# A residual sum moved from VectorE to TensorE and ScalarE in a fused state-space and mixture-of-experts layer

**Profile.** One profiled execution on the slowest core, in us unless ns is written; L12 is line 12 of the kernel. 1 busy time (PEld: TensorE's weight loads), 2 busy tenths in 40 slices (PEclk: granted clock), 3 DMA queues, 4 the chain that ended last, 5 costly groups with the idle time before them and its releaser, 6 DMA issues.

```text
span 158.9 us, 3147 instructions
## 1 busy us (share of the span) xinstructions
PE 142.8 (90%) x968; PEld 115.5 (73%) x968; DVE 92.8 (58%) x245; ACT 72.5 (46%) x158; POOL 72.4 (46%) x78
## 2 busy tenths in 40 slices
PE   1889899899979997999899899999999999999930
PEld 1754556666656566665756799999999999999920
DVE  0898899999999999996966122131312213131320
ACT  3038899885562647242432263434344343434300
POOL 7633000200068007822747704874636456488760
PEclk9999999999999999999999999999999999999996
DMA  4999999999961001162167799999989989891210
GB/s 137 261 334 266 275 286 253 284 237 197 368 216 37 21 26 57 34 85 66 38 173 228 166 249 326 229 250 295 261 209 268 209 245 231 227 240 28 20 17 0
DMA packets 24943, 29.19 MB, mean 184 GB/s; under 512 B 2125, under 2 KB 20818, under 8 KB 24928
## 3 DMA queue, kind: packets, MB, share of 16 engines
q1 hardware_dynamic: 19184, 25.57, 58.4%
q0 software_dynamic: 5552, 3.19, 13.7%
q10 hardware_dynamic: 192, 0.24, 0.6%
HBM read 17.10 MB, written 12.46 MB: 186 GB/s over the span
## 4 chain that ended last, share of the span: by engine, by line
PE 49%; issue 23%; POOL 10%; DVE 6%; ACT 5%; DMA 2%; POOLq 1%; DVEq 0%; ACTq 0%
PE bank L741 25%; PE bank L752 12%; POOL sorted_rows L287 6%; PE bank L661 3%; PE bank L648 2%; PE bank L649 2%; DMA xt<-x_in 2%; POOL rstd L279 2%; PE bank L735 1%; ACT r_abs L381 1%; DVE st L804 1%; PE bank L543 1%; POOL out L294 1%; POOLq L49 1%; ACT L350 1%
## 5 line engine op out<-in xcount | busy, mean ns | idle before, releaser
L741 PE MATMUL bank<-xT,w_up 128*128 128x128 f32 x352 | 45.1, 275 | 0.0
L741 PEld LDWEIGHTS bank<-xT,w_up 128*128 128x128 f32 x352 | 42.7, 192 | 0.0
L1068 DVE TENSOR_TENSOR hT<-sil,bank 128x512 f32<-128x512 f32 x22 | 15.1, 688 | 45.9 <-PE bank L741 45.9
L338 POOL DMA_INDIRECT out<-ys,xs x19 | 29.7, 1561 | 24.5 <-DMA xs<-sorted_rows 16.4
L279 POOL TENSOR_TENSOR rstd<-vpe,minus_half 128x4 f32<-128x4 f32 x4 | 4.2, 1046 | 43.6 <-DVE vpe L915 43.6
L752 PE MATMUL bank<-w_down,hT 128*128 x176 | 23.3, 276 | 0.0
L752 PEld LDWEIGHTS bank<-w_down,hT 128*128 128x128 f32 x176 | 21.4, 192 | 0.2 <-issue 0.2
L287 POOL DMA_INDIRECT sorted_rows<-pay,pos_i x16 | 18.2, 1138 | 6.2 <-issue 4.3
L419 ACT ACTIVATE sil<-bank 128x512 f32<-128x512 f32 x16 | 9.6, 597 | 24.6 <-PE bank L649 24.6
L501 ACT ACTIVATE sil<-bank 128x512 f32<-128x512 f32 x22 | 13.1, 597 | 14.4 <-PE bank L741 14.4
L661 PEld LDWEIGHTS bank<-w_e,hT 128*128 128x128 f32 x128 | 15.8, 191 | 4.5 <-DVE hT L986 3.6
(11 more groups left out here) (145 smaller groups left out, 197.0 us busy)
## 6 DMA issues: line engine op xcount, KB each, us to landing
w_up<-w_ff_in SPq DMA_DIRECT2D x22, 512.0 KB, 4.5
sorted_rows<-zrow SPq DMA_DIRECT2D x1, 7670.0 KB, 37.4
w_down<-w_ff_in SPq DMA_DIRECT2D x1, 1792.0 KB, 41.0
xs<-sorted_rows SPq DMA_DIRECT2D x22, 65.0 KB, 3.6
xt<-x_in SPq DMA_DIRECT2D x4, 256.0 KB, 4.5
out<-xt SPq DMA_DIRECT2D x4, 256.0 KB, 4.0
out<-y POOLq DMA_DIRECT2D x4, 256.0 KB, 8.2
w_e<-w_ff_in SPq DMA_DIRECT2D x1, 768.0 KB, 6.6
```

The source lines that it names most:

```text
L338: pool.indirect_dma_start(out, token(t), ys[:, t, :], None, bounds_check=TOKENS - 1, oob_is_err=False, compute_op=ALU.add).then_inc(added, 16)
L741: last = mm(bank[2 * q + m][:, k * P:(k + 1) * P], w_up[:, n, at:at + P], xT[:, q, :], start=True, stop=True)
L1068: dve.tensor_tensor(hT[:, q, :], sil[:, q, :], bank[2 * q + 1][:], ALU.mult).then_inc(dh, 1)
```

**Timings so far.**

| | before |
|---|---|
| time, median of 3 runs | 161.06 us (160.77 to 161.92) |
| time of the profiled execution / its span | 160.6 us / 158.9 us |
| PE busy, share of the span | 142.8 us, 90% |
| DVE busy | 92.8 us, 58% |
| ACT busy | 72.5 us, 46% |
| POOL busy | 72.4 us, 46% |
| granted TensorE clock, mean | 0.991 |
| 60 to 70 us: DVE / PE / ACT / POOL busy | 9.58 / 9.19 / 5.38 / 7.53 us of 10 |
| 100 to 159 us: PE / DVE busy | 52.49 / 14.12 us of 59 |

**Computes.**

```python
y = retrieved @ W_out + b_out + D * x          # x here is _layernorm(x)
...
x = x + _L0_attn_ref(_layernorm(x, axis=-1), ...)
x = x + _L0_ffn_ref(_layernorm(x, axis=-1), ...)
```

**Patch.** For batches 1 to 3 the sum is formed as for batch 0: TensorE adds x in the bank with a matmul against the identity, VectorE reads the statistics and the rows from the bank, and ScalarE copies the sum to x2 for its store, after the normalised rows have been read. The skip parts move behind `hidden0(b, 0)`, since the bank is now held until ScalarE's copy.

```diff
+X_ON_PE = (0, 1, 2, 3)
...
             def keep_sum(b):
 
-                act.wait_ge(xn2_done, 1)
+                act.wait_ge(xn2_done, b + 1)
                 act.activation(tiles(x2, b).rearrange("p j d -> p (j d)"), bank[SUM_BANK][:], ACT.Copy).then_inc(x2_done, 1)
...
             for b in range(1, BATCH):
                 keep_norm(b)
+                keep_sum(b)
...
             skip_part(1)
+            add_x(1)
             for b in range(1, BATCH):
                 ranks(b - 1)
                 down0(b - 1, 0)
...
                 out_proj(b)
                 down0(b - 1, 1)
                 hidden0(b - 1, 3)
-                if b + 1 < BATCH:
-                    skip_part(b + 1)
                 down0(b - 1, 2)
                 turn2(b)
                 down0(b - 1, 3)
...
                 hidden0(b, 0)
                 if b == 1:
                     project_b(BATCH - 1)
+                if b + 1 < BATCH:
+                    skip_part(b + 1)
+                    add_x(b + 1)
                 if b == BATCH - 1:
                     ranks(b)
                 hidden0(b, 1)
...
             def residual(b):
 
                 dve.wait_ge(y_mm, b + 1)
-                if b == 0:
-                    summed = bank[SUM_BANK][:].rearrange("p (j d) -> p j d", j=TB)
+                if b in X_ON_PE:
+                    summed_rows = bank[SUM_BANK][:].rearrange("p (j d) -> p j d", j=TB)
                     for j in range(TB):
-                        last = dve.bn_stats(st2[:, j:j + 1, :], summed[:, j:j + 1, :])
+                        last = dve.bn_stats(st2[:, j:j + 1, :], summed_rows[:, j:j + 1, :])
...
-                    normed = x2[:, b * TB + j, :] if b else bank[SUM_BANK][:, j * DIM:(j + 1) * DIM]
+                    normed = bank[SUM_BANK][:, j * DIM:(j + 1) * DIM] if b in X_ON_PE else x2[:, b * TB + j, :]
```

**Estimate beforehand.** VectorE is nearly always busy, but TensorE's projection holds up its last addition. Batch 1 gains 0.68 us, batches 2 and 3 lose 0.47 and 0.78: 0.57 us lost, less about 0.2, giving 161.4 us, range 160.0 to 162.7.

**After the run.** Run time went up by 0.89%.

The change made the kernel slower: 162.39 us (162.25 to 162.65, median of 4 runs) against 161.01 us before (160.77 to 161.92), a ratio of 1.0089 with a 95% interval of 1.0067 to 1.0111. The profiled execution took 162.25 us, its span is 160.2 us (before: 160.6 and 158.9 us).

What follows compares the result with a forecast made beforehand.

Steps and rivals of the forecast that it cites:

- the 2 us of three additions: Batches 1 to 3: three VectorE additions of 0.68 us, gained only if VectorE alone set the pace; forecast said it does not.
- Batch 2 loses 0.47 us: Batch 2: TensorE's projection 1.46 us later, less 0.31 us of slack and 0.68 us saved on VectorE.
- batch 3 loses 0.78 us: Batch 3: no slack, so TensorE's projection 1.46 us later, less 0.68 us saved on VectorE.
- the 0.2 us that the forecast took off: Skip transposes ahead of the projection: 0.60 us is an upper bound as they pipeline with neighbours; about 0.2 us off the loss.
- Batch 1 gains 0.68 us: Batch 1: the dropped VectorE addition counts in full, 0.68 us, as VectorE reaches it without a wait.
- the strongest way to slower: Batch 1's matmul also delays its projection, losing the first gain: 162.8 us; chance of slower by over 1% 0.24.
- ScalarE's copies cost nothing: ScalarE's copies of the sums come while it would wait for TensorE, so they add no time.

**Why the prediction was right in its mechanism and too low in its size.**

The kernel took 162.39 us, 1.38 us more than before; forecast were 161.4 us and a range of 160.0 to 162.7 us. The time fell inside the range, but the loss is more than three times the 0.4 us that was forecast. The main cause of the measured outcome is TensorE's new work ahead of the output projection: the skip transposes (four a batch, which put the skip part into the bank) and the matmul that adds x stand there, and VectorE waits for the projection. TensorE's half alone (the skip parts moved and a matmul of zeros added to the kernel before) made it 2.5 us slower, 163.5 us against 161.0 us. Dropping VectorE's additions gave most of that back, and the reads from PSUM took some of this again. Times by batch below run from one turn of the rows (TensorE's transposes of the normalised rows, once a batch) to the next; over batches 1 to 3 they add up to 45.22 us before and 46.52 us after.

**That the kernel would not gain the 2 us of three additions: right, and for the reason given.** The forecast read one wait of 0.67 us ahead of the last addition as the sign that TensorE's projection, not VectorE, ended last there, and set TensorE's new work against the 0.68 us that VectorE saves. After the change VectorE waits for the projection in all three batches, 0.24, 0.31 and 1.84 us. With TensorE's half alone the way from the first to the last turn grew by 2.68 us; dropping the additions then gave back 1.98 us, nearly three times 0.68 us. So the relief itself did count almost in full, as the forecast's sum had it: an addition between the projection and the turn of the rows is on the path, whichever engine came last before it.

**Batch 2 loses 0.47 us and batch 3 loses 0.78 us: right in kind, near in size, and for batch 2 partly by luck.** Batch 2 took 0.42 us longer (62.36 - 46.27 = 16.09 us against 62.29 - 46.62 = 15.67 us before) and batch 3 took 0.99 us longer (77.71 - 62.36 = 15.35 us against 76.65 - 62.29 = 14.36 us before). The prices were 0.86 us for the matmul, as forecast, and 0.44 us for the transposes, less than the 0.60 us of their row; the 0.2 us that the forecast took off for it was about right. TensorE's half alone cost these batches 1.03 and 1.30 us, where the forecast had 1.15 and 1.46 us. VectorE's half then gave back 0.61 and 0.31 us, where the forecast had 0.68 us for each. In batch 2 the two misses nearly cancel; in batch 3 the second is the larger.

**Batch 1 gains 0.68 us, "since VectorE reaches it without a wait": wrong, and the largest miss in one batch.** It gained 0.11 us (46.27 - 31.19 = 15.08 us against 46.62 - 31.43 = 15.19 us before). The forecast charged the matmul to batches 2 and 3 only, though it is ahead of the projection of batch 1 as well. The trace before had the numbers: that projection began at 40.50 us and lasted 1.05 us, VectorE came at 42.12 us, so 0.57 us of room stood against 0.86 us. With TensorE's half alone batch 1 lost 0.35 us, and with the rows alone read from SBUF again batch 1 was 0.25 us shorter than in the kernel after; together that is about the miss of 0.57 us. The forecast named this delay as the strongest way to slower, with the whole first gain lost, and priced it at 162.8 us. By its own terms that is 161.4 + 0.68 = 162.1 us; no term of its sum gives the other 0.7 us.

**A term was missing: VectorE reads the rows from PSUM more slowly.** The forecast moved the reads from SBUF to PSUM at no price. With the rows alone read from SBUF again, the stretch from the first to the last turn was 0.60 us shorter (45.92 against 46.52 us). The price was to be had before the change, since batch 0 already read from PSUM: 402 ns for one tile, against a median of 344 ns from SBUF in the other batches of that same trace (number, then the shortest, median and longest in ns):

```profile
L921 DVE TENSOR_SCALAR pay<-xt,mv,rstd x12: 340/344/510, 45.4 to 76.2; 128x128 f32<-128x128 f32 x12
L921 DVE TENSOR_SCALAR pay<-bank,mv,rstd x4: 402/402/405, 30.0 to 30.9; 128x128 f32<-128x128 f32 x4
```

The Trainium skill gives a reason, on the page "VectorE: DVE Perf Modes", section "Why PSUM operands drop a tier": an operation with one source can use both of VectorE's read ports on SBUF, and PSUM has only one for it. The traces agree in size; by that page's rates, 128 elements at one or two per cycle of 0.96 GHz, an estimate is 67 ns more per tile, and 60 ns were measured (401 against 341 ns within one run). No run here looks at the ports themselves.

**ScalarE's copies cost nothing: right.** Each takes 0.59 us; ScalarE waits 2.62 us for TensorE after each of the first two, and behind the third its next work starts as long after the turn of the rows as before, 1.79 us.

The two errors have one sign, and nearly account for the gap. Batch 1's delay (0.35 us) and the reads (0.60 us) make 0.95 us; forecast and measured loss differ by 1.38 - 0.4 = 1.0 us. Both could have been priced from the trace before: 0.86 - 0.57 = 0.29 us for batch 1, and twelve reads at 402 - 344 = 58 ns more, 0.70 us. Put into the sum in hindsight, they give 161.4 + 0.29 + 0.70 = 162.4 us.

**What to carry to other kernels.**

Before moving work from a busy engine to one with idle time, look whether it lands in that idle time. The four transposes cost nothing in their old place, where TensorE idled, and 0.44 us ahead of the projection for which VectorE waited. So ask what stands next in the other engine's order and who waits for it, batch by batch, and compare the room there with the price. An engine that is over 90% busy may still not set the pace everywhere: VectorE's one wait of 0.67 us said so for batch 3, while in batches 1 and 2 VectorE came last, with 0.57 and 0.31 us of room on TensorE. That room is what new work on the other engine may use before it costs anything. When an operand changes its memory, price the read anew; a batch or tile that already works the new way has the price in the old trace.

**What the runs showed of the hardware that was not expected.**

What a read from PSUM costs VectorE depends on the operation. The normalisation of a 128x128 tile took 341 ns from SBUF and 401 ns from PSUM. The statistics of a tile of that size took 281 ns from SBUF (mean, trace before) and 285 ns from PSUM (mean, trace after), nearly the same (from the trace before, then from the one after: busy us and mean ns behind the bar):

```profile
L904 DVE BATCH_NORM_STATS2 st<-xt 128x6 f32<-128x128 f32 x12 | 2.6, 281 | 0.1
L900 DVE BATCH_NORM_STATS2 st<-bank 128x6 f32<-128x128 f32 x16 | 3.6, 285 | 2.5 <-PE bank L591 2.4
```

So the 60 ns were not a fixed price of reaching PSUM in these traces.
